# Reading edge fields in mid-period, with the next period's first one-hots ahead of the last sums

**Profiler page.** The page is one execution under the profiler, slowest core; times in us unless marked ns, Lnnn a source line. Parts: engine busy times, 40 slices in busy tenths (PEclk is TensorE's granted clock), DMA queues, the critical chain, the costliest instruction groups (busy, mean ns, idle before and its releaser), DMA issues. The chain is left out here.

```text
span 5239.8 us, 60012 instructions
## 1 busy us (share of the span) xinstructions
PE 4007.1 (76%) x18694; PEld 2890.4 (55%) x18694; DVE 3870.1 (74%) x4924; ACT 1759.2 (34%) x2097; POOL 2127.6 (41%) x1441
## 2 busy tenths in 40 slices
PE   5777788888888799999999995634444440799999
PEld 3555566666666555555555552424444440577777
DVE  7888788888888687787877773568788875455554
ACT  1212111111000188888887881100000000344444
POOL 3233210000000099998998983215566660000000
PEclk8888899999999799999999997766666665899999
DMA  2222323332222222222222216520000002222221
GB/s 107 81 115 77 127 101 110 109 128 98 92 94 93 61 63 65 68 65 56 70 65 64 63 38 205 177 106 8 8 8 8 8 8 64 80 60 60 60 59 30
DMA packets 218614, 387.66 MB, mean 74 GB/s; under 512 B 92824, under 2 KB 113564, under 8 KB 217500
## 3 DMA queue, kind: packets, MB, share of 16 engines
q1 hardware_dynamic: 188960, 353.26, 22.0%
q0 software_dynamic: 16384, 6.65, 1.4%
q10 hardware_dynamic: 13056, 25.17, 1.3%
HBM read 249.53 MB, written 134.91 MB: 73 GB/s over the span
## 5 line engine op out<-in xcount | busy, mean ns | idle before, releaser
L931 POOL TENSOR_TENSOR attend_prob_lo<-attend_prob,attend_prob_hi 128x1024 fp32r<-128x1024 f32 x448 | 1065.6, 2400 | 93.8 <-PE attend_ps_o L1062 81.0
L1111 DVE CUSTOM_DVE_ANT_0 attend_spill<-attend_ring,attend_bias 128x1024 bf16<-128x1024 f32 x512 | 624.3, 1221 | 275.5 <-PE attend_ring L1000 214.6
L368 PE MATMUL project_ps_count<-project_hot_lo,project_hot_hi 128*128 128x256 bf16 x4096 | 595.1, 289 | 302.6 <-DVE project_hot_lo L466 302.6
L466 DVE TENSOR_TENSOR project_hot_lo<-project_ramp,project_lo 128x2048 bf16<-128x2048 bf16 x512 | 683.2, 1334 | 0.0
L368 PEld LDWEIGHTS project_ps_count<-project_hot_lo,project_hot_hi 128*128 128x128 bf16 x4096 | 372.5, 101 | 529.2 <-DVE project_hot_lo L466 349.3
L401 PE MATMUL project_ps_conv<-project_v_lo,project_u_hi 128*128 128x512 f32 x1152 | 520.1, 451 | 0.0
L1124 DVE TENSOR_TENSOR attend_arg<-attend_ring,attend_bias 128x1024 f32<-128x1024 f32 x384 | 468.7, 1221 | 21.7 <-PE attend_ring L1034 18.9
L1176 ACT ACTIVATE attend_prob<-attend_arg 128x1024 f32<-128x1024 f32 x384 | 406.0, 1058 | 224.4 <-DVE attend_arg L1124 202.9
L1182 ACT ACTIVATE attend_prob_hi<-attend_prob 128x1024 fp32r<-128x1024 f32 x448 | 475.3, 1061 | 15.2 <-PE attend_ps_o L1062 0.6
L401 PE MATMUL project_ps_conv<-project_v_hi,project_u_hi 128*128 128x512 f32 x1152 | 479.3, 416 | 0.7 <-POOL project_v_lo L299 0.7
L401 PE MATMUL project_ps_conv<-project_v_hi,project_u_lo 128*128 128x512 f32 x1152 | 473.8, 411 | 0.0
(11 more groups left out here) (292 smaller groups left out, 8448.6 us busy)
## 6 DMA issues: line engine op xcount, KB each, us to landing
project_v_hi<-v_rows SPq DMA_DIRECT2D x64, 544.0 KB, 3.8
project_v_lo<-v_rows SPq DMA_DIRECT2D x64, 544.0 KB, 4.7
v_rows<-project_v_hi SPq DMA_DIRECT2D x32, 544.0 KB, 2.7
v_rows<-project_v_lo SPq DMA_DIRECT2D x32, 544.0 KB, 3.7
qk_high<-project_results SPq DMA_DIRECT2D x16, 1024.0 KB, 4.0
qk_low<-project_results SPq DMA_DIRECT2D x16, 1024.0 KB, 4.8
attend_q<-qk_high SPq DMA_DIRECT2D x128, 128.0 KB, 2.5
attend_k<-qk_high SPq DMA_DIRECT2D x128, 128.0 KB, 2.8
```

The costliest lines, as they stand in the source:

```text
L368: mm = pe.matmul(ps_count[:], hot_hi[k % HOTS][:, c:c + 2, :, e].rearrange("p q h -> p (q h)"), hot_lo[k % HOTS][:, c:c + 2, :, e].rearran ...
L466: op = dve.tensor_tensor(tile[at % HOTS][:], ramp[:, 0:bins, :].unsqueeze(1).to_broadcast(shape), of[:, cols].rearrange("p (q e) -> p q e" ...
L931: pool.tensor_tensor(prob_lo[r][:], prob[r][:], prob_hi[r][:].bitcast(F32), ALU.subtract).then_inc(l_ready, 1)
L1111: dve.tensor_tensor_reduce(spill[n % 2][:], buf[:].rearrange("p a b -> p (a b)"), bias[u // B % 2][:, t * P:t * P + N], -1.0, BIG, ALU.add ...
```

**Old kernel.**

| | us |
|---|---|
| median of 3 runs | 5242.54 (5236.71 to 5244.65) |
| profiled execution | 5241.56 |
| its span | 5239.8 |
| TensorE busy | 4007.1 (76%) |
| VectorE busy | 3870.1 (74%) |
| ScalarE busy | 1759.2 (34%) |
| GpSimd busy | 2127.6 (41%) |

**Task.**

```python
y = _conv3(x, W)                      # W is Wq, Wk, Wv in turn
m = jnp.mean(y, axis=(1, 2, 3), keepdims=True)
v = jnp.var(y, axis=(1, 2, 3), keepdims=True)
y = jax.nn.gelu((y - m) * lax.rsqrt(v + EPS) * g + b, approximate=False)
...
src = jnp.concatenate([edge_index[0], loops])
dst = jnp.concatenate([edge_index[1], loops])
...
denom = jax.ops.segment_sum(ee, dst, num_segments=M)   # M = 65536 nodes
```

**Modification.** The fields of the next period are read right after the sums of group 3, into a second pair of `hi` and `lo` tiles, and the next period's first one-hots are made ahead of the sums of group 7. Eight instructions instead of eleven read the fields, two masks and the penalty being replaced by one product. The first period's fields and one-hots are made before the loop.

```diff
@@ -70,6 +70,7 @@
     VW = CT * ROWS * COLS2
     EDGE_COLS = edges.shape[1] // P
     SUB, RUN, HOTS = 16, 2, 4
+    PARSE_AT = 3
     PER_GROUP = (2, 3, 3)
     WIDTH = [SUB * n * GROUPS for n in PER_GROUP]
     FIRST = [B * sum(WIDTH[:p]) for p in range(PASSES)]
@@ -107,9 +108,9 @@
         a_scale, a_prod, a_bias = (s.sb(n, [P, 2, CT]) for n in ("a_scale", "a_prod", "a_bias"))
         src, dst = s.sb("src", [P, WIDEST], I32), s.sb("dst", [P, WIDEST], I32)
         hi_i, lo_i, key_i = (s.sb(n, [P, WIDEST], I32) for n in ("hi_i", "lo_i", "key_i"))
-        m_src, m_dst, pen = (s.sb(n, [P, WIDEST], I32) for n in ("m_src", "m_dst", "pen"))
+        m_dst, real = (s.sb(n, [P, WIDEST], I32) for n in ("m_dst", "real"))
         key_out = s.sb("key_out", [P, WIDEST])
-        hi, lo = s.sb("hi", [P, WIDEST], BF16), s.sb("lo", [P, WIDEST], BF16)
+        hi, lo = ([s.sb(f"{n}{i}", [P, WIDEST], BF16) for i in range(2)] for n in ("hi", "lo"))
         ramp_i = s.sb("ramp_i", [P, P], I32)
         ramp = s.sb("ramp", [P, P, RUN], BF16)
         hot_hi = [s.sb(f"hot_hi{i}", [P, SUB // RUN, HI, RUN], BF16) for i in range(HOTS)]
@@ -436,32 +437,29 @@
                 dve.memset(front[:, XN:RS], 0.0).then_inc(consts, 1)
                 dve.memset(zero[:], 0.0).then_inc(consts, 1)
 
-                def parse(p, q):
+                def parse(p, q, i):
                     reach(dve, edges_in, 32 * q + 32)
                     w = slice(0, WIDTH[p])
                     dve.tensor_scalar(hi_i[:, w], dst[:, w], LO_BITS, None, ALU.logical_shift_right).then_inc(fields, 1)
                     dve.tensor_scalar(lo_i[:, w], dst[:, w], P - 1, None, ALU.bitwise_and).then_inc(fields, 1)
-                    dve.tensor_scalar(m_src[:, w], src[:, w], float(M - 1), -1.0, ALU.is_lt, ALU.mult
-                                      ).then_inc(fields, 1)
                     dve.tensor_scalar(m_dst[:, w], dst[:, w], float(M), -1.0, ALU.is_lt, ALU.mult).then_inc(fields, 1)
-                    dve.tensor_scalar(pen[:, w], src[:, w], float(M - 1), float(HI), ALU.is_lt, ALU.mult
-                                      ).then_inc(fields, 1)
-                    dve.tensor_scalar(key_i[:, w], src[:, w], NODE_BITS, KEY_BASE, ALU.logical_shift_left,
-                                      ALU.bitwise_or).then_inc(fields, 1)
-                    reach(dve, fields, 6 * q + 6)
-                    dve.tensor_tensor(m_dst[:, w], m_src[:, w], m_dst[:, w], ALU.bitwise_and).then_inc(masks, 1)
-                    dve.tensor_tensor(key_i[:, w], key_i[:, w], dst[:, w], ALU.bitwise_or).then_inc(masks, 1)
-                    dve.tensor_tensor(hi[:, w], hi_i[:, w], pen[:, w], ALU.add).then_inc(masks, 1)
-                    dve.tensor_copy(lo[:, w], lo_i[:, w]).then_inc(masks, 1)
-                    reach(dve, masks, 4 * q + 4)
+                    dve.scalar_tensor_tensor(key_i[:, w], src[:, w], NODE_BITS, dst[:, w], ALU.logical_shift_left,
+                                             ALU.bitwise_or).then_inc(fields, 1)
+                    reach(dve, fields, 4 * q + 4)
+                    dve.scalar_tensor_tensor(real[:, w], src[:, w], float(M - 1), m_dst[:, w], ALU.is_lt, ALU.mult
+                                             ).then_inc(masks, 1)
+                    dve.tensor_copy(lo[i][:, w], lo_i[:, w]).then_inc(masks, 1)
+                    reach(dve, masks, 2 * q + 2)
                     reach(dve, keys_stored, 16 * q)
-                    dve.tensor_tensor(key_out[:, w].bitcast(I32), key_i[:, w], m_dst[:, w], ALU.bitwise_and
-                                      ).then_inc(parsed, 1)
-
-                def one_hot(p, b, at):
+                    dve.scalar_tensor_tensor(hi[i][:, w], real[:, w], -float(HI), hi_i[:, w], ALU.mult, ALU.add)
+                    dve.scalar_tensor_tensor(key_out[:, w].bitcast(I32), key_i[:, w], KEY_BASE, real[:, w],
+                                             ALU.bitwise_or, ALU.bitwise_and).then_inc(parsed, 1)
+                    reach(dve, parsed, q + 1)
+
+                def one_hot(p, b, i, at):
                     cols = slice(at * SUB, (at + 1) * SUB)
                     reach(dve, counted, blocks(p, b) + at + 1 - HOTS)
-                    for tile, of, bins in ((hot_hi, hi, HI), (hot_lo, lo, P)):
+                    for tile, of, bins in ((hot_hi, hi[i], HI), (hot_lo, lo[i], P)):
                         shape = [P, SUB // RUN, bins, RUN]
                         op = dve.tensor_tensor(tile[at % HOTS][:], ramp[:, 0:bins, :].unsqueeze(1).to_broadcast(shape),
                                                of[:, cols].rearrange("p (q e) -> p q e", e=RUN).unsqueeze(2)
@@ -563,9 +561,7 @@
                     q = B * p + b
                     start = first and p == 0
                     per = PER_GROUP[p]
-                    parse(p, q)
-                    for n in range(per):
-                        one_hot(p, b, n)
+                    ahead = (p + 1, 0) if last else (p, b + 1)
                     if first and p:
                         lower_weights(p, NP - 1)
                     for g in range(GROUPS):
@@ -581,8 +577,13 @@
                                 affine(p - 1 if first else p, q - 1, 1 - i)
                         if g + 1 < GROUPS:
                             for n in range(per):
-                                one_hot(p, b, per * (g + 1) + n)
+                                one_hot(p, b, i, per * (g + 1) + n)
+                        elif ahead[0] < PASSES:
+                            for n in range(PER_GROUP[ahead[0]]):
+                                one_hot(ahead[0], ahead[1], 1 - i, n)
                         combine(p, q, g, i)
+                        if g == PARSE_AT and ahead[0] < PASSES:
+                            parse(ahead[0], q + 1, 1 - i)
                         if last and p + 1 < PASSES:
                             if g == 2:
                                 form_weights(p + 1)
@@ -602,6 +603,9 @@
                     lower_weights(0, idx)
                 dve.wait_ge(consts, 6)
                 dve.wait_ge(params_in, 16 * 6)
+                parse(0, 0, 0)
+                for n in range(PER_GROUP[0]):
+                    one_hot(0, 0, 0, n)
                 passes(dve, period)
                 deviation(B * PASSES - 1, 1)
                 affine(PASSES - 1, B * PASSES - 1, 1)
```

**Effect.** The edit saved 2.6% of the run time.

The changed kernel took 5109.82 us (median of 4 runs, 5101.16 to 5123.77), the kernel before 5243.59 us beside it (4 runs). The ratio is 0.9744, with a 95% interval of 0.9723 to 0.9765: about 134 us less. The profiled execution's span is 5104.1 us, for 5239.8 before.

The account below looks back on a forecast made before the run. In the later passes TensorE was taken to set the pace inside a period and VectorE at the turnover. Savings of 107 us there and 18 us in the first pass made 125 us: 5118 us, range 5075 to 5170.

Parts of the forecast that it names:

- a gap of 7.4 us at each turnover: Later passes, between images: TensorE idles 7.43 us while VectorE reads the fields and makes the first one-hots; the change removes this.
- idle time there: VectorE after the turnover: it idles 4.25 us until TensorE returns the mean, so it has room for the moved work.
- The sum for the later passes: Second and third pass: 118 us of turnovers, less 24, plus 13 given back by the first counts, makes 107 us saved.
- 118 us of gap: Later passes: 16 turnovers of 7.4 us each, during which TensorE waits, are saved.
- 24 for slips in mid-period: Later passes: the wait at the second group and some mid-period slips cost 1.5 us more in each of 16 periods.
- 13 for TensorE's pace: Later passes: the first counts, 1.89 us after the gap against 1.08 later, give back 0.8 us in each of 16.
- 56 us of gap: First pass: eight turnovers of about 7 us; 46 waits there cost 130.7 us, the longest 7.7.
- a third, 18 us: First pass: only this much of the turnovers' 56 us is saved, since the reading now falls where VectorE is slow.

**Why the prediction was right.**

**Main cause.** The kernel became faster, 5109.8 us for 5243.6, because at the turn from one image to the next TensorE no longer waits for VectorE: the one-hots, the tiles that the next image's first counting matmuls multiply, are ready. In the third of the three passes over the images that wait was 7.43 to 7.91 us and is none, and a period (the work on one image) went from 66.97 to 57.40 us. With the edge fields read in mid-period but those one-hots made at the turnover, the kernel took 5211.4 us; with both, 5109.8. With the eight reading instructions alone, in the old place, it took 5216.1. So the one-hots ahead are worth 102 of the 134 us. They can only be made there because the fields have been read by then; the reading's move by itself is worth 5 us by the medians and 15 by the traces at the end of the stage.

**The mechanism and the total held.** The prediction read a gap of 7.4 us at each turnover from the waits, judged that VectorE has idle time there to do the work earlier, and forecast 125 us less; 134 were measured.

**The sum for the later passes was near in total, wrong in its parts.** It took 118 us of gap, minus 24 for slips in mid-period, plus 13 for TensorE's pace: 107 us, alike in both passes, that is 6.7 us a period. Measured were 9.6 in the third pass and 5.4 in the second: two errors that stand against each other, so that the closeness of their sum is in part luck. The traces show 119 us from the end of the first pass's last image to that of the third's: 74 in the third pass (536.6 to 462.7) and 45 in the second (545.3 to 500.3). In the third pass nothing slipped and the pace gave more than the 0.8 us a period that was set down for the first eight counts: TensorE's busy time fell by 2.0, and with waits of only 1.27 us the granted clock stayed at 1.00 where it had been 0.93. The two levels show in the convolution matmuls behind the old gap of 7.43 us: they start at 1109.22, 1109.65 and 1110.07 us, 0.43 apart, and then at 1110.30 and 1110.53, 0.23 apart, the second being the 2.4 GHz level. The Trainium skill ("TensorE: Matmul & The Clock Gate", "What's actually happening") says that the array falls back to 1.2 GHz after idling and returns to 2.4 GHz with activity; the trace agrees. In the second pass the slips cost more than the 1.5 us a period that was set down: a period there is 4.3 us longer than in the third pass, and TensorE waits 4.0 us in place of 1.3.

**What the prediction missed in the second pass.** VectorE has no slack left. Its only wait in a period is the 3.9 us for the image's mean, and GpSimd's subtraction holds one one-hot for 3.91 us in place of 0.68. Before, the same delay was hidden: the second and the third pass took 67.13 and 66.97 us a period. With that subtraction cut to 16 of 1024 columns, which leaves the low parts of the other columns unfinished, the second pass ran at 57.54 us a period for 61.68.

**The first pass: size about right by luck, the reason other.** The prediction took 56 us of gap and kept a third, 18 us, because the reading would fall where VectorE is slow. The gap was smaller: about 7 us a turnover was taken from the longest wait, but six of the pass's seven turnovers waited 4.25 to 4.42 us and only the last 7.69, 34 us in all. The periods of the first pass gave 28 us, less 4 lost ahead of the first image's end. The reading was indeed held: 17.0 us for eight instructions. But the waits of TensorE did not shrink at all (19.1 us a period before, 19.8 after); what fell is its busy time, 64.3 to 60.2 us a period, with three waits a period for seven. Of the blocks of eight counts in five periods, 23 took over 1.2 us before (1.89 at the slower level, 1.08 at the faster) and 15 after. So less of TensorE's work ran at the slower level, which fits, but no run isolated it. Seen from VectorE, the period of 79.97 us is 66.7 busy and 13.3 idle, 68.2 and 15.5 before; when the reading was put into an idle stretch of VectorE in that pass, the idle time fell to 10.6, the period to 77.02 and the kernel to 5078.1 us.

**What stays open.** The traces differ by 143 us at the end of the stage and by 136 at the end of the kernel. The untouched stages behind it took 3455 to 3476 us in the profiled executions of all seven kernels, so that 7 us are not told from their scatter. And the eight instructions alone gave 1.75 us a period in the first pass, where their reading is only about 0.5 us shorter in the later ones; TensorE's busy time fell there by 1.5, with a granted clock of 0.89 for 0.87 and 19 slow blocks of counts for 23. The waits were nearly the same, and after waits of 3.35 and 3.41 us the counts were slow in some periods and not in others; no run shows what decides it.

**What to carry to other kernels.**

At a turnover, look for the first product that the busiest engine needs, and see that it is ready there; taking other work out of the gap but leaving that product in it gave 5 to 15 us; with that product ready as well it was 106. Then expect that delays which the gap had hidden, like the held one-hot, become waits of their own. Work that is moved earlier is best put where its engine idles: the same eight instructions cost 17.0 us under GpSimd's work and about 2.6 in a wait for ScalarE.

**What the runs showed of the hardware.**

A one-hot or an instruction of the reading that meets a running GpSimd instruction is held until that one ends, whatever its own length: a 128x1024 one-hot of 0.68 us that began at 941.13 us, 1.43 us after a GpSimd subtraction, ended at 945.04, just after that one's end at 944.50, and the first two instructions of the reading in the first pass, 0.28 us each where nothing holds them, took 2.91 and 2.16 us. GpSimd waits likewise: the same subtraction took 6.04 us where a one-hot ran until 1.57 us after its start, and 4.80 where one ran until 0.32 us after it. The sums that read PSUM were not held (0.68 us beside the same subtraction). The Trainium skill ("SBUF — State Buffer", "SBUF: two separate sides") describes the pair of ports that VectorE and GpSimd share as an exclusive lock: of a GpSimd instruction and a VectorE one that needs the pair, whichever begins first has it for the whole instruction and the other waits. The trace agrees, and adds that in a chain of GpSimd instructions the two engines take turns, so that VectorE loses about the same time with eight long or eight short instructions there (66.4 and 66.7 us busy a period).

GpSimd gains from short ones: two of its formations of the next image took 4.13 us beside the reading and 5.47 beside one-hots (in the kernel before).
